# Edge step of a graph network layer: other order of TensorE and VectorE work, and message columns in units of 32

### Which function is being tuned?

```python
hid = jax.nn.silu(edge_scalars @ fc_w1 * _inv(R))
w = hid @ fc_w2 * _inv(FC_HID)
w1, w2, w3, w4, w5 = jnp.split(w, [64, 128, 160, 192], axis=-1)
es = h_s[edge_src]
ev = h_v[edge_src]
e0 = edge_attr[:, :1]
e1 = edge_attr[:, 1:4]
m_s1 = w1 * es * e0
m_s2 = w4 * jnp.einsum('eci,ei->ec', ev, e1) * _inv(3)
m_v1 = (w2 * es)[:, :, None] * e1[:, None, :]
m_v2 = w3[:, :, None] * ev * e0[:, :, None]
m_v3 = w5[:, :, None] * jnp.cross(ev, e1[:, None, :]) * _inv(2)
mid_s = jnp.concatenate([m_s1, m_s2], axis=-1)
mid_v = jnp.concatenate([m_v1, m_v2, m_v3], axis=1)
agg_s = jax.ops.segment_sum(mid_s, edge_dst, num_segments=n) * inv_nn
agg_v = jax.ops.segment_sum(mid_v, edge_dst, num_segments=n) * inv_nn
o_s = agg_s @ lin2_ws * a * _inv(S_MID)
o_v = jnp.einsum('nci,cd->ndi', agg_v, lin2_wv) * a[:, :, None] * _inv(V_MID)
```

### What was edited?

TensorE: `linear2` of the step before now stands ahead of `turn(1)` instead of behind it. VectorE: the one-hots of the next step and the two halves of `split` (now of the next step, not the one after) move into the middle of `messages`; the two weighings stand one behind each `add`. Layout: the messages lie in 14 units of 32 columns and the sums in 10, 320 columns instead of 352. The four products of a tile move 160 columns each, where before one moved 192 (and the sums had a gap of 32 zeros in half of the partitions); the sums of a window are interleaved in PSUM and the copy of ScalarE sorts them. The rows of the linear layer's weights follow the new places.

```diff
-M_C, M_A, M_FY, M_FZ, M_DX, M_DY, M_B, M_DZ, M_FX, MSG = 0, 96, 160, 192, 224, 256, 288, 352, 384, 416
+U_C, U_A, U_FY, U_DX, U_FZ, U_B, U_DY, U_FX, U_DZ, UNITS = 0, 3, 5, 7, 8, 9, 10, 12, 13, 14
+MSG = NV * UNITS
-SUM_X, SUM_GAP, SUM_Z, SUM_0, SUM_Y, SUMS = 0, 160, 192, 0, 160, 352
-TURNED_AT = (0, 224, 96)
+SUMS = 10 * NV
+TURNED_AT = (0, 6 * NV, 3 * NV)
...
-                act.activation(b["sums"][:, half, :], b["sum_ps"][half][:, 0:SUMS], ACT.Copy)\
+                act.activation(b["sums"][:, half, :].rearrange("p (t k c) -> p t k c", t=2, c=NV),
+                               b["sum_ps"][half][:, 0:SUMS].rearrange("p (k t c) -> p t k c", t=2, c=NV), ACT.Copy)\
                    .then_inc(b["sum_ok"], 1)
...
-                dve.tensor_tensor(
-                    blocks(m, M_A, 2, M_B - M_A, NS), blocks(w, W_AB, 2, NS, NS),
-                    g[:, :, 0:NS].unsqueeze(2).broadcast_to([P, STEP_TILES, 2, NS]), ALU.mult)
-                for at, of, first, count in ((M_C, W_C, 0, 3), (M_DX, W_D, 0, 2), (M_FY, W_F, 1, 2),
-                                             (M_DZ, W_D, 2, 1), (M_FX, W_F, 0, 1)):
-                    last = dve.tensor_tensor(
-                        blocks(m, at, count, NV, NV),
-                        w[:, :, of:of + NV].unsqueeze(2).broadcast_to([P, STEP_TILES, count, NV]),
-                        blocks(g, NS + NV * first, count, NV, NV), ALU.mult)
-                last.then_inc(b["msg_ok"], 1)
+                def vectors(units, of, comps):
+                    count = len(range(UNITS)[units])
+                    return dve.tensor_tensor(
+                        m[:, :, units, :], w[:, :, of:of + NV].unsqueeze(2).broadcast_to([P, STEP_TILES, count, NV]),
+                        ev[:, :, comps, :], ALU.mult)
+
+                dve.tensor_tensor(m[:, :, U_A:U_A + 2, :], w1, es, ALU.mult)
+                dve.tensor_tensor(m[:, :, U_B:U_B + 3:2, :], w2, es, ALU.mult)
+                if left >= 1:
+                    onehots(i, n + 1)
+                vectors(slice(U_C, U_C + 3), W_C, slice(0, 3))
+                if left >= 1:
+                    split(i, n + 1, 0)
+                vectors(slice(U_DX, UNITS, 3), W_D, slice(0, 3))
+                if left >= 1:
+                    split(i, n + 1, 1)
+                vectors(slice(U_FY, U_FZ + 1, 3), W_F, slice(1, 3))
+                vectors(slice(U_FX, U_FX + 1), W_F, slice(0, 1)).then_inc(b["msg_ok"], 1)
...
                     add(0, at[0])
                 if left >= 1:
-                    onehots(i, n + 1)
+                    weigh(i, n + 1, 0)
                 if n >= 1:
                     dve.wait_ge(b["out_added"], 2 * step - 1)
                     add(1, at[1])
                 if left >= 1:
-                    for p in range(PAIRS - 1):
-                        weigh(i, n + 1, p)
-                if left >= 2:
-                    split(i, n + 2)
+                    weigh(i, n + 1, 1)
...
-                pe.wait_ge(b["split_ok"], step + 1)
+                pe.wait_ge(b["split_ok"], 2 * step + 2)
...
-                    (hi[:, SUM_0:SUM_0 + 5 * NV], s0, m[:, M_C:M_C + 5 * NV], first, end),
-                    (lo[:, SUM_Z:SUM_Z + 5 * NV], sz, m[:, M_FZ:M_FZ + 5 * NV], first, end),
-                    (hi[:, SUM_Y:SUM_Y + 6 * NV].rearrange("p (k c) -> p k c", k=2), sy, y_runs, False, end),
-                    (lo[:, SUM_X:SUM_X + 5 * NV], sx, m[:, M_DY:M_DY + 5 * NV], False, end),
+                    (hi[:, 0:10:2, :], s0, m[:, U_C:U_C + 5, :], first, end),
+                    (lo[:, 0:5, :], sz, m[:, U_DX:U_DX + 5, :], first, end),
+                    (hi[:, 1:10:2, :], sy, m[:, U_FY:U_FY + 9:2, :], False, end),
+                    (lo[:, 5:10, :], sx, m[:, U_B:U_B + 5, :], False, end),
...
                 turn(0, i, n)
                 if left >= AHEAD:
                     hidden(i, n + AHEAD)
-                turn(1, i, n)
                 if n >= 1:
                     linear2(i, n - 1)
+                turn(1, i, n)
```

More of the change, by code:

```diff
@@ L49 @@
 EST_COLS = PAIRS * P + 4 * STEP_TILES
-M_C, M_A, M_FY, M_FZ, M_DX, M_DY, M_B, M_DZ, M_FX, MSG = 0, 96, 160, 192, 224, 256, 288, 352, 384, 416
+U_C, U_A, U_FY, U_DX, U_FZ, U_B, U_DY, U_FX, U_DZ, UNITS = 0, 3, 5, 7, 8, 9, 10, 12, 13, 14
+MSG = NV * UNITS
 W_AB, W_C, W_F, W_D = 0, 128, 160, 192
-SUM_X, SUM_GAP, SUM_Z, SUM_0, SUM_Y, SUMS = 0, 160, 192, 0, 160, 352
-TURNED_AT = (0, 224, 96)
-B_ROW = (32, 32, 64)
-CROSS = ((0, 0, 2, -1), (0, 96, 1, 1), (1, 96, 0, -1), (1, 0, 2, 1), (2, 0, 1, -1), (2, 32, 0, 1))
+SUMS = 10 * NV
+TURNED_AT = (0, 6 * NV, 3 * NV)
+B_SLOT = (2, 1, 0)
+CROSS = ((0, 0, 1, -1), (0, 96, 2, -1), (2, 0, 0, 1), (2, 96, 1, 1), (1, 0, 2, 1), (1, 96, 0, -1))
 BANK = 512
@@ L152, in _ @@
                 (k["scs"][0:P:2, 0, :], sc_ws), (k["scs"][1:P:2, 1, :], sc_ws),
-                (ws[32:64, 0, :], lin2_ws[64:96, :]), (ws[96:128, 0, :], lin2_ws[64:96, :]),
+                (ws[32:64, 0, :], lin2_ws[64:96, :]), (ws[64:96, 0, :], lin2_ws[64:96, :]),
                 (ws[0:96, 1, :], lin2_ws[0:96, :]),
@@ L158, in _ @@
                 to += [(k["l1v"][d, d], lin1_wv), (k["scv"][d, d], sc_wv)]
-                at = B_ROW[c]
-                to += [(wv[at:at + 64, c, d], lin2_wv[0:64, :]),
+                to += [(wv[32:96, B_SLOT[c], d], lin2_wv[0:64, :]),
                        (wv[NV * c:NV * c + NV, 3, d], lin2_wv[64:96, :])]
@@ L705, in messages @@
                     dve.wait_ge(b["sum_mm"], 2 * step - 2)
-                m = b["msg"][:, n % 2, :, :]
+                m = b["msg"][:, n % 2, :, :].rearrange("p t (u c) -> p t u c", c=NV)
                 w = b["w_ps"][:, :].rearrange("p (t c) -> p t c", t=STEP_TILES)
                 g = b["rows"][:, n % RING, :, :]
[L710 to L713, removed]
@@ L724, in messages @@
-                last.then_inc(b["msg_ok"], 1)
-            def split(i, n):
+                w1, w2 = (w[:, :, at:at + NS].rearrange("p t (k c) -> p t k c", c=NV) for at in (W_AB, W_AB + NS))
+                es = g[:, :, 0:NS].rearrange("p t (k c) -> p t k c", c=NV)
+                ev = g[:, :, NS:FEAT].rearrange("p t (k c) -> p t k c", c=NV)
+                def vectors(units, of, comps):
[3 more added lines that the diff above has]
+                        ev[:, :, comps, :], ALU.mult)
@@ L727, in split @@
+                vectors(slice(U_FY, U_FZ + 1, 3), W_F, slice(1, 3))
+                vectors(slice(U_FX, U_FX + 1), W_F, slice(0, 1)).then_inc(b["msg_ok"], 1)
+            def split(i, n, t):
                 step = RING * i + n
-                dve.wait_ge(b["hid_ok"], step + 1)
+                if t == 0:
+                    dve.wait_ge(b["hid_ok"], step + 1)
                 u = n % 2
-                for t, first, second in ((0, slice(0, 64), slice(64, 128)), (1, slice(64, 128), slice(0, 64))):
-                    last = dve.tensor_sub(b["hid2"][second, u, t, :], b["hid"][first, u, :],
-                                          b["hid2"][first, u, t, :].bitcast(F32))
@@ L733, in split @@
-                last.then_inc(b["split_ok"], 1)
+                first, second = ((slice(0, 64), slice(64, 128)), (slice(64, 128), slice(0, 64)))[t]
+                dve.tensor_sub(b["hid2"][second, u, t, :], b["hid"][first, u, :],
+                               b["hid2"][first, u, t, :].bitcast(F32)).then_inc(b["split_ok"], 1)
             def add(half, base):
@@ L761, in body @@
                 if left >= 1:
-                    for p in range(PAIRS - 1):
-                        weigh(i, n + 1, p)
-                if left >= 2:
-                    split(i, n + 2)
-            for ps in b["sum_ps"]:
-                dve.memset(ps[0:64, SUM_GAP:SUM_Z], 0.0)
+                    weigh(i, n + 1, 1)
             dve.memset(b["out_ps"][0:OUTS, 0:2 * P], 0.0).then_inc(b["zeroed"], 1)
@@ L773, in _ @@
                 weigh(0, 0, p)
-            split(0, 0)
-            split(0, 1)
+            split(0, 0, 0)
+            split(0, 0, 1)
             dve.wait_ge(b["zeroed"], 1)
@@ L810, in sum_tile @@
                 ps = b["sum_ps"][t // TILES_W]
-                m = b["msg"][:, n % 2, t, :]
+                m = b["msg"][:, n % 2, t, :].rearrange("p (u c) -> p u c", c=NV)
                 s0, sx, sy, sz = (b["s"][:, n % 2, t, c, :] for c in range(4))
-                run = M_B - M_FY
-                y_runs = m[:, M_FY:M_FY + 2 * run].rearrange("p (k c) -> p k c", k=2)[:, :, 0:3 * NV]
-                lo, hi = ps[0:64, :], ps[64:128, :]
+                lo = ps[0:64, 0:SUMS].rearrange("p (u c) -> p u c", c=NV)
+                hi = ps[64:128, 0:SUMS].rearrange("p (u c) -> p u c", c=NV)
                 for out, lhs, rhs, start, stop in (
-                    (hi[:, SUM_0:SUM_0 + 5 * NV], s0, m[:, M_C:M_C + 5 * NV], first, end),
-                    (lo[:, SUM_Z:SUM_Z + 5 * NV], sz, m[:, M_FZ:M_FZ + 5 * NV], first, end),
-                    (hi[:, SUM_Y:SUM_Y + 6 * NV].rearrange("p (k c) -> p k c", k=2), sy, y_runs, False, end),
```

(5 more changed lines are left out.)

### What did one profiled run look like?

One profiled execution on the slowest core, in us unless ns is written; L12 is line 12 of the kernel. 1 busy time (PEld: TensorE's weight loads), 2 busy tenths in 40 slices (PEclk: granted clock), 3 DMA queues, 4 the chain that ended last, 5 costly groups with the idle time before them and its releaser, 6 DMA issues. The chain is left out here.

```text
span 2341.7 us, 64776 instructions
## 1 busy us (share of the span) xinstructions
PE 2256.2 (96%) x21698; PEld 1931.5 (82%) x21698; DVE 1835.2 (78%) x4040; ACT 1523.2 (65%) x4292; POOL 1584.6 (68%) x1611
## 2 busy tenths in 40 slices
PE   5979999999999999999999999999999999999976
PEld 4758888888888888888888888888888888888853
DVE  5757888788778878887887788788878887887768
ACT  3856666666666666666666666666666666666667
POOL 0257777777777777777777777777777777777601
PEclk9979999999999999999999999999999999999975
DMA  4533333333333333333333333333333333333326
GB/s 119 167 89 93 89 88 91 90 88 87 90 85 87 87 89 87 85 87 89 85 87 89 87 86 86 90 86 85 87 89 86 87 88 87 85 87 90 80 75 201
DMA packets 145209, 217.27 MB, mean 93 GB/s; under 512 B 32512, under 2 KB 116160, under 8 KB 145168
## 3 DMA queue, kind: packets, MB, share of 16 engines
q0 software_dynamic: 79408, 144.20, 22.8%
q1 hardware_dynamic: 65472, 71.78, 11.3%
q10 hardware_dynamic: 288, 0.85, 0.1%
HBM read 200.65 MB, written 16.06 MB: 93 GB/s over the span
## 5 line engine op out<-in xcount | busy, mean ns | idle before, releaser
L579 POOL DMA_INDIRECT gathered<-h_table,src_sb x1563 | 1551.2, 992 | 534.8 <-issue 411.6
L653 ACT ACTIVATE weighted_onehot<-onehot,edge_stream 128x64 f32<-128x64 f32 x2088 | 527.3, 335 | 281.0 <-DVE onehot L680 281.0
L720 DVE TENSOR_TENSOR messages<-weights_ps,gathered 128x384 f32<-128x384 f32 (+2 forms) x1305 | 575.2, 507 | 0.0
L822 PE MATMUL sums_ps_b<-messages,weighted_onehot 128*64 128x160 f32 (+1 forms) x6264 | 549.9, 308 | 0.0
L822 PE MATMUL sums_ps_a<-messages,weighted_onehot 128*64 128x160 f32 (+1 forms) x6264 | 524.0, 310 | 0.0
L822 PEld LDWEIGHTS sums_ps_b<-messages,weighted_onehot 128*64 128x64 f32 x6264 | 476.0, 136 | 17.6
L738 DVE TENSOR_TENSOR acc<-acc,out_ps 96x128 f32 x524 | 147.1, 281 | 403.5 <-PE out_ps L860 403.1
L822 PEld LDWEIGHTS sums_ps_a<-messages,weighted_onehot 128*64 128x64 f32 x6264 | 433.0, 137 | 29.9 <-issue 0.2
L803 PE MATMUL weights_ps<-fc,hidden_parts 128*128 128x224 f32 x3132 | 414.7, 282 | 3.4 <-DVE messages L720 3.4
L803 PEld LDWEIGHTS weights_ps<-fc,hidden_parts 128*128 128x128 f32 x3132 | 372.9, 193 | 4.2 <-issue 4.2
L840 PEld LDWEIGHTS turned_ps<-ident,sums 128*128 128x128 f32 x1566 | 161.9, 141 | 237.5 <-ACT sums L633 165.0
(11 more groups left out here) (96 smaller groups left out, 1428.9 us busy)
## 6 DMA issues: line engine op xcount, KB each, us to landing
edge_stream<-in_edge_stream SPq DMA_DIRECT2D x261, 204.0 KB
gathered<-h_table,src_sb POOLq DMA_INDIRECT x1563
y<-out_rows POOLq DMA_DIRECT2D x14, 560.0 KB, 3.8
xin<-in_x SPq DMA_DIRECT2D x24, 320.0 KB, 3.4
h_table<-rows POOLq DMA_DIRECT2D x24, 320.0 KB, 4.4
x_again<-in_x SPq DMA_DIRECT2D x14, 320.0 KB, 3.0
x_again<-in_x SPq DMA_DIRECT2D x14, 240.0 KB, 2.8
src_sb<-in_src ACTq DMA_DIRECT2D x1, 783.0 KB, 6.6
```

The costliest lines, as they stand in the source:

```text
L579: pool.indirect_dma_start(b["rows"][:, slot, t, :], None, table[:, :], bass.IndirectOffsetOnAxis(ap=of, axis=0)).then_inc(b["rows_in"][slo ...
L653: last = act.activation(b["s"][:, n % 2, t, c, :], b["hot"][:, t, :], ACT.Copy, scale=b["est"][:, n % RING, at:at + 1])
L720: last = dve.tensor_tensor(blocks(m, at, count, NV, NV), w[:, :, of:of + NV].unsqueeze(2).broadcast_to([P, STEP_TILES, count, NV]), blocks ...
L822: last = pe.matmul(out, lhs, rhs, start=start, stop=stop, skip_group_check=True)
```

### How fast was the old version?

| | |
|---|---|
| median of 3 runs | 2344.31 us (2343.77 to 2345.44) |
| the profiled execution: its own time | 2343.36 us |
| its span in the trace | 2341.7 us |
| TensorE matmul busy | 2256.2 us (96%), 21698 instructions |
| TensorE weight load busy | 1931.5 us (82%) |
| VectorE busy | 1835.2 us (78%), 4040 instructions |
| ScalarE busy | 1523.2 us (65%), 4292 instructions |
| GpSimd busy | 1584.6 us (68%), 1611 instructions |
| granted TensorE clock, 200 to 2200 us | 1.00 |
| DMA share, 200 to 2200 us | 0.33 |

### What happened to the run time?

Change in run time: +4.6%.

The changed kernel takes 2449.93 us (2445.47 to 2463.76, 4 runs) where the kernel before takes 2344.04 us: the ratio is 1.046, 95% interval 1.042 to 1.050. It is slower, where 2274 us had been forecast.

What follows compares the result with a forecast made beforehand. GpSimd's gathers were to bound the kernel at 7.77 us a step. Of roughly 180 us that TensorE would allow, 55 us of waits plus 15 us of lead would be saved: 2344 - 70 = 2274 us, range 2238 to 2305 us.

Steps and rivals of the forecast that it cites:

- GpSimd's floor: In GpSimd's edge steps: six gathers with their issue take 7.77 us a step, expected to set the pace behind TensorE.
- one more slow gather: On GpSimd: another overlap with VectorE could add a slow gather a step, costing 0.3 us, or give as much back.
- the term of 0.99 us: On GpSimd: each gather takes 0.99 us, plus 0.30 us of issue, so six take 7.77 us.
- TensorE's two terms: On TensorE: linear layer moved (about 0.55 us) and fewer columns (0.16 us) cut a step from 8.07 to about 7.4 us.
- a hole: TensorE standing still before the second turn, 0.69 us after the last weight load; the linear layer would hide about 0.55 us.
- The rival that was named: On VectorE: strided blocks and work between them delay the messages gating the next weights; 8.3 us steps, about 2400 us; slower 0.04.

### Why was the prediction wrong?

**The main cause.** The change made the kernel 106 us slower (2344.0 to 2449.9 us) because in it VectorE's new order holds GpSimd's gathers, and GpSimd sets the pace. An unhindered gather takes 0.945 us; what the 1563 gathers took above that, the held time, is 254 us instead of 74 us. With VectorE's order alone put back, layout and TensorE's order kept, the held time is 6 us and the kernel takes 2197.7 us, 0.938 of the time before. With only the add to the accumulator moved out from between the two weighings of the one-hots, it is 93 us and 2289.1 us.

In seven kernels GpSimd waits for nobody between gathers. In all of them the time is 1477 us of unhindered gathers (1563 x 0.945), 476 us of issue between them, the held time, and a rest of 239 to 248 us in which no gathers run:

| kernel | held, us | VectorE's wait for gathered rows, us | measured, us | rest, us |
|---|---|---|---|---|
| changed | 254 | 456 | 2449.9 | 243 |
| changed, add ahead of both weighings | 93 | 269 | 2289.1 | 243 |
| both orders, old layout (traced execution) | 94 | 227 | 2288.6 | 242 |
| changed, weighings with one SBUF input | 3 | 0 | 2203.6 | 248 |
| changed, VectorE's order undone | 6 | 0 | 2197.7 | 239 |
| changed, both orders undone (the layout alone) | 64 | 0 | 2262.3 | 245 |
| before, add between the weighings | 145 | 0 | 2343.1 | 245 |

The sum alone doesn't say who sets the pace; the waits for gathered rows do. In the first three kernels VectorE waits for them, and the holds cost time. In the last four nobody does: TensorE sets the pace, and the holds fit into its step. In the last two six gathers with their holds take just as long as TensorE's step (7.75 and 8.06 us), so there the holds seem to follow from the pace. That the gathers drift against VectorE until this is so is argued, not shown.

The new order doesn't cost time in every phase. In the old layout both new orders gave 2288.6 us in one execution, faster than before; in three others, which have no trace, they gave about 2581 us, and whether held gathers took that time is open.

**Who holds whom.** A gather that starts while VectorE runs an instruction with two inputs in SBUF (weighing, one-hots, split) ends no sooner than about 0.82 us behind that instruction's end (so did 4580 of 4610 in all traces; the other 30 started in the instruction's first 0.04 us and were not held). Beside the messages or the add to the accumulator, which take one input from PSUM, the median is 0.95 us. In the changed kernel the gather that started at 1206.23 us, beside the first weighing, was held even until the second had ended at 1207.60 us, and took 2.19 us. The Trainium skill, "SBUF — State Buffer", section "Who interferes with whom", says that such an instruction contends with a GpSimd instruction that reads SBUF, through a shared read interface, and that the second to come is blocked for the whole instruction. The traces agree for the gather: it waits for the end of an instruction and isn't slowed to another rate. The other way round they don't: a weighing that starts while a gather is under way takes 0.68 us, the same as alone. With the weighing replaced by a maximum over the same 512 columns with a single input, which leaves out the factors of the edge attributes, the four gathers that started more than 0.05 us into it took 0.94 to 0.96 us.

**GpSimd's floor: the right engine, the wrong size.** The prediction said that GpSimd would take over the pace at 7.77 us a step, from 0.99 us a gather and 0.30 us of issue, and that one more slow gather would cost 0.3 us of it. That GpSimd took over was right. The step that failed is the term of 0.99 us: it was carried over as a property of the gather, but it is 0.945 us and a hold of 0.28 us a step (74 / 261) that belonged to the phase of the old order. In the changed kernel the hold is 0.97 us a step (254 / 261), so a step takes 8.47 us; with VectorE's order undone it is 0.02 us, and a step takes 7.5 us. The rest of the sum held: with the old hold of 74 us the sum of the table gives 1477 + 476 + 74 + 243 = 2270 us, where 2274 had been said. The range didn't follow from its own reason. One slow gather of 0.3 us more or less in each step is 78 us over 261 steps, but 2238 to 2305 us allows 36 us down and 31 us up; and the holds of 1.2 us that came were longer than any in the trace of the kernel before (0.53 us at most).

**Why the phase settles badly.** In the changed kernel VectorE's messages wait for the last gathered rows (456 us over the run), so the weighings, it seems, come at a fixed distance behind a gather. First weighing, add and second weighing span 1206.12 to 1207.60 us, 1.48 us, and a gather starts every 1.25 us, so there is hardly a phase in which none meets a weighing; in 149 steps it was the first that was met. Two weighings next to each other span 1.29 us, and where their phase fits, as with VectorE's order undone, they pass between two starts. That it is this fit, and not the add between by itself, is shown by the kernel before with only the add moved between the weighings: its time didn't change (2343.1 us, ratio 1.000), since its gathers met the one-hots and the second weighing instead, and the 145 us of holds stayed within TensorE's step. How the phase comes about is argued from these traces; it wasn't varied by itself.

**TensorE's two terms.** The layout was to save 0.16 us a step by counting columns one behind the other (672 to 640 for a tile); alone it took the kernel from 2342.5 to 2262.3 us, 80 us or 0.31 us a step. The products to the lower and the upper 64 columns of the array run beside each other: in the changed kernel their starts come in pairs 7 ns apart, a pair every 0.136 us. Before, one side had 352 columns for each tile and the other 320, the starts drifted apart, and the longer side seems to have set the time: from the first to the last of the 48 starts of a step it took 3.47 us, and 3.18 us after. That is 8% less; 352 to 320 is 9%, and 672 to 640 would be 5%. The Trainium skill, "TensorEngine Tiling (Array Packing)", section "Key Properties", has tiles of the array work independently, and the starts agree. The move of the linear layer was to hide 0.55 us of a hole; from the first turn to the next weights it saved 0.21 us (2.80 us with the layout alone, 2.59 us with the move added), because the hidden product fills most of what looked empty: the linear layer starts 0.65 us behind it (1201.37 to 1202.02 us). Both terms together came to 0.5 us where 0.7 us had been forecast, with the sizes the other way round, and TensorE's step to 7.5 us and not 7.4.

**The rival that was named.** It was that strided blocks slow VectorE's messages and these gate the weights. The messages' instructions kept their time (a product of 576 columns 753 ns after, 747 ns before), and VectorE waited 1.8 us a step for gathered rows. The messages did come late for the weights (TensorE waited 206 us for them over the run), but because the rows came late. The kernel ended slower, though not in the way named.

**Still open.** Why a gather is held through two weighings in some kernels and through one in others: in the kernel before all that were held by the first of two adjacent weighings were held through that one only, in the changed kernel all were held through both with an add between, and with the add ahead of both again six in the first 240 us were. In the kernel with VectorE's order undone and in the one with the layout alone one each was as well, without an add between. What puts the kernel with both orders and the old layout at 2289 us once and at 2581 us three times was not traced either. Leaving the weighings as they are but taking their second input from PSUM wasn't tried; it would have tested the second SBUF input without a change of the instruction's kind.

### What carries over to other kernels?

- Where GpSimd issues gathers, look for the shortest duration of one, not the mean: in these kernels what lay above it was time in which VectorE held it, and it changed with each reordering of VectorE. Line up the starts of the long ones with VectorE's instructions that read two SBUF operands before giving GpSimd a floor.
- An engine with slack can still set the time by where its instructions fall. Here two weighings next to each other (1.29 us) fit between gathers 1.25 us apart, and with an add between them the changed kernel fell into a pattern that kept meeting one; try such instructions next to each other, and test the parts of a joined change one by one: here the layout alone (2262 us) and the layout with TensorE's order (2198 us) were both good, and VectorE's order on top of them took it all back. Held time by itself is no loss: it costs only where somebody waits for the rows.
- Where matmuls fill two halves of the array side by side, even out the two sides: here the time followed the longer side (9% fewer columns, 8% less time) and not the sum of columns.

### What did the runs show of the hardware that was not expected?

- Apart from those held through two weighings, a gather is held only by what runs when it starts: one that is under way keeps its 0.945 us although a weighing starts 0.09 us later. So the same work of VectorE costs it from 6 to 254 us in these kernels.
- A gather holds no weighing back: one that starts while a gather is under way takes its 0.68 us all the same. The waiting goes one way only.
- The same kernel took 2289 us in one execution and about 2581 us in three, at granted clocks of 0.974 to 0.979. Why is open.
